# Expert masks broadcast by TensorE instead of by DMA, and three staging buffers for the weight cast

**Trace summary.** How to read it: one execution, slowest core, us unless ns; L and a number is a source line. 1 busy time by engine, 2 the same in 40 slices (tenths; PEclk the granted TensorE clock), 3 DMA queues, 4 the chain that set the end, 5 groups by cost and what they waited for, 6 DMA issues and landing times.

```text
span 4616.7 us, 52905 instructions; the slowest of 8 cores (4584.7 to 4616.7 us)
## 1 busy us (share of the span) xinstructions
PE 3718.9 (81%) x14672; PEld 1478.4 (32%) x14914; DVE 1989.0 (43%) x3462; ACT 1573.9 (34%) x2245; POOL 112.2 (2%) x213
## 2 busy tenths in 40 slices
PE   4579999589888888888345799996988888888883
PEld 3331222133333333333134312221433333333331
DVE  3504477333155255254345045773331551552544
ACT  4223466233133133133042234662331331331330
POOL 1000111000000000000000000000000000000000
PEclk9986699799999999999755856997999999999996
DMA  6325666333534533533311100001335336345332
GB/s 142 61 37 105 124 119 121 81 114 127 138 132 156 130 153 134 144 129 130 80 69 28 37 19 0 1 1 60 123 133 133 150 128 151 128 158 121 152 122 68
DMA packets 115423, 477.66 MB, mean 103 GB/s; under 512 B 28032, under 2 KB 28064, under 8 KB 73168
## 3 DMA queue, kind: packets, MB, share of 16 engines
q1 hardware_dynamic: 85952, 356.61, 21.0%
q0 software_dynamic: 29200, 117.66, 15.5%
HBM read 541.34 MB, written 50.36 MB: 128 GB/s over the span
## 4 chain that ended last, share of the span: by engine, by line
PE 67%; DMA 19%; DVE 6%; issue 4%; ACT 3%; SPq 0%; DVEq 0%; ACTq 0%; POOL 0%; POOLq 0%
PE ps L1000 30%; DMA w1r<-scrW 10%; PE psOT L642 7%; PE psS L734 7%; PE ps L1064 7%; DMA wor<-wo 5%; PE psBC L665 3%; PE psOT L695 3%; PE psC L532 2%; PE psA_r L396 2%; PE psA_tr L370 2%; DMA rowsl<-rows 1%; PE psC L578 1%; PE psC L554 1%; DMA arena<-x 1%
## 5 line engine op out<-in xcount | busy, mean ns | idle before, releaser
L1000 PE MATMUL ps<-xnT,w1r 128*128 128x512 bf16 x8028 | 1818.2, 382 | 252.5 <-DMA w1r<-scrW 193.5
L1000 PEld LDWEIGHTS ps<-xnT,w1r 128*128 128x128 bf16 x8192 | 790.0, 98 | 1282.7 <-issue 382.3
L1009 ACT ACTIVATE gbuf<-ps,b_sb 128x512 bf16<-128x512 f32 x1024 | 701.6, 687 | 1276.6 <-PE ps L1000 1026.9
L743 ACT ACTIVATE etb<-psS 128x1024 bf16<-128x1024 f32 x512 | 523.2, 1024 | 396.1 <-PE psS L734 378.9
L1018 DVE TENSOR_TENSOR sel<-gbuf,mbc 128x512 bf16<-128x512 bf16 x256 | 109.0, 426 | 1242.4 <-ACT gbuf L1009 1242.4
L1064 PE MATMUL ps<-wor,interT 128*128 128x512 bf16 x2008 | 469.7, 392 | 95.8 <-DMA wor<-wo 85.5
L642 PE MATMUL psOT<-etb,v 128*65 128x512 bf16 x1024 | 376.0, 455 | 0.0
L734 PE MATMUL psS<-qT,kT 64*128 64x512 bf16 x1024 | 366.9, 445 | 4.0 <-DVE v L588 2.0
L1064 PEld LDWEIGHTS ps<-wor,interT 128*128 128x128 bf16 x2048 | 202.4, 100 | 363.1 <-issue 145.2
L655 DVE RECIPROCAL arena<-psOT 1x512 f32<-1x512 f32 x64 | 214.5, 3352 | 215.9 <-PE psOT L642 215.8
L370 PE MATMUL psA_tr<-eye_f,arena 128*128 128x128 f32 x256 | 89.9, 445 | 248.8 <-DVE arena L350 113.7
(11 more groups left out here) (101 smaller groups left out, 2372.2 us busy)
## 6 DMA issues: line engine op xcount, KB each, us to landing
w1r<-scrW SPq DMA_DIRECT2D x256, 1024.0 KB, 7.3
wor<-wo POOLq DMA_DIRECT2D x64, 1024.0 KB, 8.9
castslot<-w POOLq DMA_DIRECT2D x128, 256.0 KB, 4.9
scrW<-castslot SPq DMA_DIRECT2D x128, 256.0 KB, 3.1
arena<-x SPq DMA_DIRECT2D x16, 1024.0 KB, 6.8
arena<-x SPq DMA_DIRECT2D x32, 512.0 KB, 5.1
out<-arena SPq DMA_DIRECT2D x32, 512.0 KB, 2.9
wslot<-qwT POOLq DMA_DIRECT2D x2, 2048.0 KB, 14.7
```

What stands on the lines that cost most here:

```text
L743: E.emit("scalar", lambda s, par_=spar, pair_=pair, eo=eoff: s.activation(etb_t[:, eo + pair_ * 1024:eo + (pair_ + 1) * 1024], ps_s[par_][ ...
L1000: t_.matmul(ps8[:, gp_ * 512:(gp_ + 1) * 512], w1r[:, sl_, cc_ * 512 + ic_ * 128:cc_ * 512 + (ic_ + 1) * 128], xnT[:, cc_, 8 + tb_ * 512:8 ...
L1009: E.emit("scalar", lambda s, e_=e, icg_=icg, gp_=gpar: s.activation(gbuf[:, icg_ % 2, e_, :], ps8[:, gp_ * 512:(gp_ + 1) * 512], AF.Gelu, ...
```

**Old kernel.**

| | before |
|---|---|
| time, median of 2 runs | 4871.31 us (4761.14 and 4981.48) |
| the profiled execution's own time | 4618.45 us |
| its span (slowest core) | 4616.7 us |
| TensorE busy | 3718.9 us (81%) |
| VectorE busy | 1989.0 us (43%) |
| ScalarE busy | 1573.9 us (34%) |
| chain of waits: TensorE / DMA / VectorE | 67% / 19% / 6% |
| expert matmuls, 8028 recorded | 1818.2 us busy, 382 ns each |
| idle before them, most of it for W1 loads | 252.5 us, of which 193.5 us |
| mask loads | 32 of 128 KB, 6.0 us from issue to landing |

**Computes.**

```python
def reference(x, ...):
    xn = _layernorm(x)
    x = x + attn(xn) + ffn(xn)

def ffn(xn):                       # H = 1024, I = 4096, E = 4 experts
    logits = x @ W_router
    expert_idx = jnp.argmax(logits, axis=-1)
    h = jnp.einsum('th,ehi->tei', x, W1) + b1
    h = jax.nn.gelu(h, approximate=False)
    onehot = jax.nn.one_hot(expert_idx, E, dtype=x.dtype)
    intermediate = jnp.einsum('te,tei->ti', onehot, h)
    y = intermediate @ Wo + bo + x
    return _layer_norm(y, ln_gamma, ln_beta)
```

**Modification.** The masks no longer go through DRAM. In each block of phaseB, for each expert and each of four 128-token tiles, VectorE multiplies the identity by the mask column (a diagonal matrix, in one of two buffers) and TensorE multiplies a matrix of ones by it into the last bank of ps8; VectorE then copies the 512 columns to mbc. castslot gets three buffers in place of two, with a semaphore pair for each.

```diff
-    cslot = cast_ctx.enter_context(nc.sbuf_tensor("castslot", [128, 2, 1024], BF16))
+    cslot = cast_ctx.enter_context(nc.sbuf_tensor("castslot", [128, 3, 1024], BF16))
...
-            sl = half % 2
+            sl = (piece * 4 + half) % 3
...
-        E.emit("tensor", lambda t_, b_=b, nc_=ncol: t_.transpose(
-            ptr0[0:nc_, :], masks_all[:, b_ * nc_:(b_ + 1) * nc_], eye_f[:, :]),
-            waits=[(sV, sV.n)], incs=[(sT, 1)])
-        mtt = sT.n
-        E.emit("vector", lambda v, nc_=ncol: v.tensor_copy(
-            mtb_bf[0:nc_, :], ptr0[0:nc_, :]),
-            waits=[(sT, mtt), (sMK, 16 * b)], incs=[(sV, 1)])
-        mte = sV.n
-        E.emit("sync", lambda s, b_=b, nc_=ncol: s.dma_start(
-            maskd[b_, 0:nc_, :], mtb_bf[0:nc_, :]),
-            waits=[(sV, mte)], incs=[(sMK, 16)])
...
-            wv_ = sV.n
+            m_diag = [0, 0]
             for e in range(NE):
-                E.emit("sync", lambda s, e_=e, tb_=tb, b_=b: s.dma_start(
-                    mbc[:, e_, :].rearrange("p (g q) -> p g q", g=4),
-                    maskd[b_, 16 * tb_ + e_:16 * tb_ + e_ + 13:4, :]
-                    .rearrange("(o g) p -> o g p", o=1).broadcast_to((128, 4, 128))),
-                    waits=[(sMK, 16 * (b + 1)), (sV, wv_)],
-                    incs=[(sMB, 16)])
-            m_mbc_grp = sMB.n
+                for tl in range(4):
+                    gt_ = b * NT + tb * 4 + tl
+                    dp = tl % 2
+                    E.emit("vector", lambda v, e_=e, g2=gt_, dp_=dp: v.tensor_scalar(
+                        diag_bf[:, dp_, :], eye_bf[:, :],
+                        masks_all[:, NE * g2 + e_:NE * g2 + e_ + 1], None, op0=ALU.mult),
+                        waits=[(sV, mark["A_v"] if (e == 0 and tl == 0) else 0),
+                               (sT, m_diag[dp]),
+                               m_fin1.get((tb - 1, 3), (sV, 0))],
+                        incs=[(sV, 1)])
+                    mdg = sV.n
+                    E.emit("tensor", lambda t_, tl_=tl, dp_=dp: t_.matmul(
+                        ps8[:, 3584 + tl_ * 128:3584 + (tl_ + 1) * 128],
+                        onesq_bf[:, :], diag_bf[:, dp_, :], start=True, stop=True),
+                        waits=[(sV, mdg), (sV, m_mbc_ev if tl < 2 else 0)],
+                        incs=[(sT, 1)])
+                    m_diag[dp] = sT.n
+                E.emit("vector", lambda v, e_=e: v.tensor_copy(mbc[:, e_, :], ps8[:, 3584:4096]),
+                       waits=[(sT, m_diag[0]), (sT, m_diag[1])], incs=[(sV, 1)])
+                m_mbc_ev = sV.n
...
-                        waits=[(sSC, mg), (sMB, m_mbc_grp),
+                        waits=[(sSC, mg), (sV, m_mbc_ev),
```

More of the change, by code:

```diff
@@ L117, in build_nc @@
     eye_d = nc.dram_tensor("eye", [128, 128], F32, kind="ExternalInput").ap()
-    maskd = nc.dram_tensor("maskd", [nb, NT * 4, 128], BF16, kind="Internal").ap()
     st = contextlib.ExitStack()
@@ L128, in build_nc @@
     sCONST = mksem("sCONST")
[L129 to L132, removed]
+    sCAST = [mksem(f"sCAST{i}") for i in range(4)]
+    sCSTO = [mksem(f"sCSTO{i}") for i in range(4)]
     sSCR = [mksem(f"sSCR{i}") for i in range(2)]
@@ L159, in build_nc @@
     onesq_bf = sb("onesq_bf", [128, 128], BF16)
-    mtb_bf = sb("mtb_bf", [64, 128], BF16)
     murstd = sb("murstd", [128, 2 * nb * NT], F32)
@@ L222, in build_nc @@
     cast_ctx = contextlib.ExitStack()
-    cslot = cast_ctx.enter_context(nc.sbuf_tensor("castslot", [128, 2, 1024], BF16))
+    cslot = cast_ctx.enter_context(nc.sbuf_tensor("castslot", [128, 3, 1024], BF16))
     mark["scr_pieces"] = {}
-    cast_state = {"chain": [(sCSTO[0], 0), (sCSTO[1], 0)], "idx": 0, "ops": []}
+    cast_state = {"chain": [(sCSTO[i], 0) for i in range(3)], "idx": 0, "ops": []}
     for piece in range(NE * NIS):
         for half in range(4):
-            sl = half % 2
+            sl = (piece * 4 + half) % 3
             srcap = w1_d[piece, :, half * 1024:(half + 1) * 1024]
@@ L248, in drain_cast @@
             if cast_state["idx"] % 4 == 0:
-                mark["scr_pieces"][piece] = (chain[0], chain[1])
+                mark["scr_pieces"][piece] = tuple(chain)
     def phaseA(b):
@@ L460, in phaseA @@
         emit_masks(NP - 1)
-        ncol = NT * NE
-        E.emit("tensor", lambda t_, b_=b, nc_=ncol: t_.transpose(
-            ptr0[0:nc_, :], masks_all[:, b_ * nc_:(b_ + 1) * nc_], eye_f[:, :]),
-            waits=[(sV, sV.n)], incs=[(sT, 1)])
-        mtt = sT.n
-        E.emit("vector", lambda v, nc_=ncol: v.tensor_copy(
-            mtb_bf[0:nc_, :], ptr0[0:nc_, :]),
-            waits=[(sT, mtt), (sMK, 16 * b)], incs=[(sV, 1)])
-        mte = sV.n
-        E.emit("sync", lambda s, b_=b, nc_=ncol: s.dma_start(
-            maskd[b_, 0:nc_, :], mtb_bf[0:nc_, :]),
-            waits=[(sV, mte)], incs=[(sMK, 16)])
         ctxA.close()
@@ L770, in phaseB @@
     def phaseB(b, n_scr):
-        barrier(extra=[(sCAST[0], sCAST[0].n), (sCAST[1], sCAST[1].n),
-                       (sCSTO[0], sCSTO[0].n), (sCSTO[1], sCSTO[1].n)])
+        barrier(extra=[(s_, s_.n) for s_ in sCAST] + [(s_, s_.n) for s_ in sCSTO])
         ctx = contextlib.ExitStack()
```

**Predicted.** TensorE was taken to bound the feed-forward stage; chain 75 + clock 13 - mask loads 24 - transpose 4 = +60 us on 4618. With earlier timed runs above the profiled one, it predicted 4690 us, range 4620 to 4880.

**Effect.** The kernel now needs 1.8% more time.

| | before | after |
|---|---|---|
| time, median | 4804.54 us (10 runs) | 4943.55 us (11 runs) |
| lowest run | 4612.72 us | 4698.51 us |
| ratio of undisturbed runs, 95% interval | | 1.0182 [1.0112, 1.0251] |
| the profiled execution's span | 4616.7 us | 4705.0 us |
| mean span of its 8 cores | 4600.8 us | 4694.2 us |

The change makes the kernel 1.8% slower (the interval runs from 1.1% to 2.5%). In about half of the runs of either kernel the cores of one die or both had a lower clock and took up to 14% longer; the medians contain such runs, the ratio and the profiles don't.

A forecast was written before the change was run, and what follows sets the result against it.

The forecast's parts named there:

- the direction and the place: Slower, through work at token-block boundaries after the second output-slice copy and ahead of the expert matmuls: +60 us on 4618.
- the chain: Block boundary, before expert matmuls: 16 diagonal products, 16 small matmuls, 4 copies delay TensorE about 9.4 us per block, 75 us.
- the round of two tiles: Within each expert's mask work at the block boundary: two products and two matmuls estimated at 0.75 us, two rounds per expert.
- The copy with its hand-over: End of each expert's mask work: 0.7 us for the 512-column copy plus about 0.15 us of hand-over.
- the clock: Matmuls after the roughly 8 us idle stretch at each block start run slower: 1.7 us, eight times, 13 us.
- the refund: Taken off: 3 us per block, 24 us, without mask loads before the first output-weight reload; about 4 us for the transpose.
- the transpose that goes at the end of each first stage: End of each first stage: removing the transpose and its copy gives back about 4 us.
- the cast: Weight cast: the third staging buffer speeds a chain that ends some 65 us before its stage does, so gains nothing.
- the range in microseconds: Whole kernel time: 4620 to 4880 us around 4690, wide upward because earlier timed runs lay above the profiled one.
- The rival that didn't come: First output-weight wait goes altogether, 8 times (8.0 + 1.7) = 78 us, and rounds cost less: about 4600 us; no separate chance.

**Why the prediction was half right.**

The main cause of the slowdown is that TensorE stands still at the start of each feed-forward block while VectorE and TensorE hand the mask tiles to and fro: the expert matmuls begin 10.4 us later than before at each inner boundary, and then start at half clock. With the same products, matmuls and copies placed between the expert matmuls instead of ahead of them, the kernel took 0.9993 times the time of the kernel before [0.9972, 1.0013], where the change takes 1.0182.

**Right: the direction and the place.** The prediction put the cost on the boundary between two blocks, ahead of the expert matmuls, summed it to +60 us on 4618 and named 4690 us (1.6% more than the profiled execution before). It gave a time within 2% its highest chance, 0.72. Measured were 1.8% [1.1%, 2.5%], undisturbed runs of 4699 to 4727 us, and 83 us between the means of the cores over the undisturbed runs (4609.0 and 4692.3).

**Right, a little low: the chain.** The prediction took 9.4 us per block for the 16 products, 16 small matmuls and 4 copies in a row, 75 in all. The six inner boundaries grew from 8.0 to 70.4 us, 10.4 each, and the two first blocks start 17.9 us later together: 80 us. The term that was short is the round of two tiles. It was taken as 0.75 us; the first round of an expert took 0.91 (1258.94 to 1259.85), the second 0.99 until its copy began (1260.84). The copy with its hand-over was taken as 0.85 us and took 0.61 until the next product. An expert so took 2.51 us, not 2.35.

**Right: the clock.** A stretch of waiting with 16 small matmuls in it was expected to cost 13 us in all through the lower clock behind it. The loss in the first 12 us of the expert matmuls of the eight blocks rose from 4.0 to 15.4 us, 11.4. With 25 more matmuls per block placed where TensorE had been waiting, the chain took as long, the clock stayed full, and the ratio fell to 1.0110. The Trainium skill ("TensorE: Matmul & The Clock Gate", "Wait — 56ns, not 53.3ns?") gives 426.7 ns for a matmul of 512 columns at the lower clock and 215.7 at the higher; the trace agrees with it, the first weight loads behind the gap standing 0.43 us apart, and with the mask work spread the expert matmuls at the full clock 0.216 us.

**Wrong: the refund.** This is the step that failed. The prediction took off 24 us, 3 us in each of eight blocks, because the mask loads no longer stand ahead of the Wo loads, and 4 us for the transpose that goes at the end of each first stage. With the mask reloads alone left out of the kernel before, the ratio was 0.9980 [0.9960, 1.0000] and the mean of the cores over the undisturbed runs 4599.0 us instead of 4609.0: about 10 us, not 24. Two readings of the trace were behind the error. The 7.97 us wait for the first Wo reload, from which the 3 us were estimated, is that of one block, where it is longest: the longest idle time of TensorE among the first 70 of a Wo stage's 256 matmuls was, in the mean of the cores, 8.1, 6.1, 5.2 and 2.3 us in the first sequence and 4.6, 4.7, 5.4 and 2.1 in the second. And the last block of each sequence has no mask load behind it, so only six blocks had anything to give back. With the change TensorE's waits for Wo fell from 82.3 to 67.9 us, 1.8 per block. In the profiled executions its waits for W1 rose at the same time from 178.6 to 189.2 us, but the one profiled execution of the kernel before was 8 us faster than the mean of its runs, and whether they rise stays open. Of the 4 us for the transpose at most 2 came: the attention stages ended 1.4 and 0.6 us earlier, where the cores differ by 7 us among themselves.

Chain and clock together make 91 us, and the runs show 83. So all the rest came to about -8 us where the prediction had -28; that, and the chain's 5 us less the clock's 2, is the way from its 60 to 83.

**Right: the cast.** The third staging buffer was given nothing. With two buffers the changed kernel stands at 1.0185, with three at 1.0182, although the last cast store was issued at 741.5 us in the mean of the cores instead of 832.0. The reason given was misread in size: before the change that store was issued at 828.9 us and the attention stage ended at about 871, some 42 us later and not 65.

**Wrong: the range in microseconds.** The measured median, 4943.55 us, lies above the 4880 that ended it. No term of the sum accounts for that, since with every term as measured the time comes to about 4700 us. The upper end was set from the two timed runs before, 4761 and 4981 us, and lay below the higher of them.

**The rival that didn't come.** The strongest case for a time that is not slower was that the whole first Wo wait goes, eight times 8.0 us and 1.7 us of lower clock behind each, 78 us. There were no 78 us to win, as the waits of the eight blocks above show, and the wait didn't go altogether: in the first block 2.34 us were left on one core, 3.5 in the mean, and the low clock behind it stayed.

**What to carry to other kernels.**

A broadcast by DMA that lands behind other work costs little (here about 10 of 4609 us); a short to-and-fro between two engines costs its full latency when it stands in program order ahead of the bound engine's work: here 10.3 us for 16 matmuls that cost 1.4 us when they were placed between others. So place such work where the bound engine has something else to do between its steps, and count with it the clock that the idle stretch leaves behind. Before a wait seen in one block is multiplied by the number of blocks, look at the others: here it was the longest of eight, and two had no such load at all.

**What the runs showed of the hardware.**

- Adding work made a kernel faster: 25 matmuls per block in TensorE's idle stretches took the time from 1.0182 to 1.0110 times that of before (means of the cores over the undisturbed runs 4692.3 and 4663.6 us). 44 matmuls recorded in 12 us, in short pieces with 9.45 us busy, kept the clock at 2.4 GHz; 17 in 10.4 us (3.87 us busy) did not.
- A round of two tiles from VectorE's products to TensorE and back takes longer than either engine is busy in it: 0.91 us for a round in which the two products take 0.42 us and the two matmuls 0.45, and 0.35 to 0.48 us of each engine's time in it is waiting for the other.
- A mask load of 128 KB took 6.0 us from issue to landing, where the residual input's loads of 512 KB took 5.1 us. Its rows are pieces of 256 bytes; packets under 512 bytes fell from 28032 to 10976 with the change. The Trainium skill ("DMA: Bandwidth & Descriptors", "Specifications") states that pieces under 512 bytes don't reach line rate; the two times here fit that, but no run sets the size of the pieces apart from the other loads in flight.
